# Eight places for the experts' rows, and VectorE in the first sums of the second attention

## The chip, the cores and the metric

The kernel runs on one core of a Trainium2 chip. The metric is the device time of one execution in microseconds (us). Three runs of the kernel before gave 684.99, 686.23 and 687.47 us, so the median is 686.23. The profile comes from a further execution, which took 690.83 us.

## What is computed

Sixteen sequences of 128 tokens of 256 numbers pass through two layers. Each layer is an attention on a context, and a feed-forward part behind it; each part normalises its input and adds its output to it. The feed-forward part of layer 0 routes every token to 8 of 64 experts, each of which takes at most 64 tokens:

```python
x = x + _L0_xattn_ref(_layernorm(x, axis=-1), ctx_512, ...)
x = x + _L0_ffn_ref(_layernorm(x, axis=-1), gate_w, wg, wu, wd)
x = x + _L1_xattn_ref(_layernorm(x, axis=-1), ctx_512, ctx_512)
x = x + _L1_ffn_ref(_layernorm(x, axis=-1), w_gate, w_up, w_down)

# in _L0_ffn_ref, H = 256, I = 96, E = 64 experts, K = 8 of them for a token
h = jax.nn.silu(jnp.einsum('ech,ehi->eci', inp, wg)) * jnp.einsum('ech,ehi->eci', inp, wu)
out = jnp.einsum('eci,eih->ech', h, wd)
g = out_pad[eid, slot] * (w.reshape(-1) * valid.astype(w.dtype))[:, None]
y = jnp.zeros((T, Hd), x.dtype).at[tok].add(g)
```

## The kernel before

Every engine has its own program, written out by hand in the order in which it issues; semaphores join them. A sequence of 128 tokens is a tile `X[:, b, :]` with a token per partition, for b = 0 to 15. The program has four stages: first attention with routing, experts, second attention, second feed-forward part.

**Scatter.** In the first attention GpSimd sends each normalised token, with its weights and its number, from one of four buffers `XR[:, r, :]` to a table `sent` in HBM, by indirect DMAs (line 1668). The last of them are issued at the end of this stage. Then `XR` is not used any more.

**Experts.** They come in pairs, j = 0 to 31, with 128 rows of `sent` each. The rows of a pair are loaded by `rows_in` on ScalarE's DMA queue (line 1509) into `XG[:, j % RING, :]`, with `RING = 4`. Four loads are issued ahead; the load of pair j + 4 is issued when the rows of pair j are transposed and its hidden rows are ready. TensorE's turn j is: products of pair j + 1 with its weights (`expert_up`, line 694), transpose of the hidden rows of pair j (`expert_turn`, line 701), transpose of the expert rows of pair j + 2 (`expert_rows`, line 679), output of pair j (`expert_down`, line 709). VectorE copies the output to one of six buffers `OS` (line 1133), and GpSimd adds it by an indirect DMA with addition (`add`, line 1717) to one of three tables `summed[q]`, q = j % 3. Add j waits for the one before it in the same table, and VectorE's copy for add j - 6. The weights of 24 pairs lie in "rooms", which are parts of tiles that stand idle; rooms 20 to 23 are in `MID`. SyncE's queue loads them, and those of pairs 24 to 31 as pairs 0 to 7 are done (lines 338 and 339).

**The three tables are summed.** For each b, SyncE loads two halves of three tables, 6 x 256 numbers per token, into `YL[:, u]` with u = b % 2, in `NV` (`sums_in`, line 409). GpSimd's `total` adds them in three steps, 768, 256 and 256 wide (lines 1729 to 1731), the last of which writes `X[:, b, :]` and signals `x2_ready`.

**Second attention.** VectorE's step `attend1(b)` takes statistics of row tile b + 3 (lines 1196 to 1203), waits for GpSimd's power -0.5 of the variance, the rsqrt (`root`, line 1652), normalises the tile to `xq` (line 1224) and splits it in parts for the bfloat16 products (lines 1231, 1237, 1248); between these it takes the maxima of scores (line 1160) and splits them (lines 1219 to 1241). GpSimd's `queries1` writes the other parts (lines 1751 to 1757), and its `add_outputs` adds the attention to `X` (line 1744). TensorE turns the parts (line 735) and computes scores (lines 753 and 771). The first steps, b = -3 to 1, are written ahead of the loop.

Of the kernel before, what the change touches and what calls it, by code (L numbers as in the profile page):

```python
# [28 lines left out]
RING = 4  # L29
# [6 lines left out]
AGAIN = 8  # L36
# [38 lines left out]
def build(nc, x, ctx, fold, gate_t, wgu, wd, w1, w2, consts, out):  # L75
    es = ExitStack()
    with es:
# [63 lines left out]
        XG = sb("XG", [128, RING, XT])  # L141
# [33 lines left out]
        YL = NV[:, 0:2 * 2 * NSUM * D].rearrange("p (u q d) -> p u q d", u=2, q=2 * NSUM)  # L175
# [55 lines left out]
        dve_own = sem("dve_own"); act_own = sem("act_own"); pool_own = sem("pool_own")  # L231
# [24 lines left out]
        added = [sem(f"added{q}") for q in range(NSUM)]; zero_ready = sem("zero_ready"); tok_ready = sem("tok_ready"); blank_ready = sem("blank_ready")  # L256
# [4 lines left out]
        w12_moved = sem("w12_moved"); w2_cleared = sem("w2_cleared"); wsum_ready = sem("wsum_ready")  # L261
# [12 lines left out]
        yl_in = [sem("yl_in0"), sem("yl_in1")]; x2_ready = sem("x2_ready")  # L274
# [15 lines left out]
        def parts_of(part, n, k):  # L290

            return CB[part][:, :, :].rearrange("p b (j k d) -> p (b j) k d", k=2, d=DH)[:, :, k, :].unsqueeze(
                2).to_broadcast([128, B * 4, n, DH])

# [15 lines left out]
        def _(sp):  # L310
# [21 lines left out]
            def weights_in(j):  # L332

                if j < NW:
                    signal = ld_rooms[[first <= j < end for first, end in groups].index(True)]
                else:
                    signal = ld_again[(j - NW) % AGAIN]
# [4 lines left out]
            sp.wait_ge(blank_ready, 1)  # L342
# [5 lines left out]
            sp.wait_ge(zero_ready, 1)  # L348
# [74 lines left out]
            for q in range(NSUM):  # L423
                sp.wait_ge(added[q], len(range(q, NPE, NSUM)) * 16)
            for b in range(7):
                sums_in(b, b % 2)
            for b in range(4, B):
                if b + 3 < B:
                    sums_in(b + 3, (b + 3) % 2)
# [10 lines left out]
        def _(pe):  # L440
# [162 lines left out]
            def route_places(b, u):  # L603
# [3 lines left out]
                if isinstance(b, int) and b == 1:  # L607
                    pe.wait_ge(wsum_ready, 1)
# [66 lines left out]
            def expert_rows(j, u):  # L675

                pe.wait_ge(ring_in[j % RING], j // RING * 16 + 16)
                for c in range(2):
                    last = nc.tensor.transpose(bank[u][:, c * 128:c * 128 + 128], XG[:, j % RING, c * 128:c * 128 + 128],  # L679
# [3 lines left out]
            def expert_up(j, u):  # L683
# [6 lines left out]
                else:  # L690
                    pe.wait_ge(ld_again[(j - NW) % AGAIN], (j - NW) // AGAIN * 32 + 32)
# [226 lines left out]
        def _(dve):  # L918
# [13 lines left out]
            nc.vector.tensor_copy(XG[:, 0, XW:XT], CO[:, C_NONE:C_NONE + 1]).then_inc(blank_ready, 1)  # L932
# [179 lines left out]
            def hidden(j):  # L1112
# [3 lines left out]
                nc.vector.tensor_scalar(SI[:, j:j + 1], XG[:, v, XW:XT], CO[:, C_HALF:C_HALF + 1], None, ALU.add)  # L1116
                for e in range(2):

                    w = XG[64 * e:64 * e + 64, v, j * 2 + D + e:j * 2 + D + e + 1]
# [61 lines left out]

            def attend1(b, u):
# [10 lines left out]
                if query:  # L1193
                    dve.wait_ge(x2_ready, b + 4)
# [55 lines left out]
            for b in range(-3, 2):  # L1250
# [99 lines left out]
        def _(act):  # L1350
# [21 lines left out]
            pieces = [(w, c, W1F[:, (c * 2 + w) * F1:(c * 2 + w) * F1 + F1]) for c in range(2) for w in range(2)]  # L1372
            pieces += [(2, c, W2F[:, c * FT * D // 2:(c + 1) * FT * D // 2]) for c in range(2)]
# [4 lines left out]
            def weight_sums(first):  # L1378

                act.wait_ge(w12_moved, 16 + 16 * FT)  # L1380
                for n in range(first, first + 3):
                    w, c, piece = pieces[n]
                    nc.scalar.activation(scratch[:, 0:piece.shape[-1]], piece, ACT.Abs,
                                         accum_out=wsum[:, w, c:c + 1]).then_inc(act_own, 1)
                    act.wait_ge(act_own, n + 1)
# [85 lines left out]
            act.sem_inc(wsum_ready, 1)  # L1471
# [36 lines left out]
            def rows_in(j):  # L1508
                nc.scalar.dma_start(XG[:, j % RING, :],
# [110 lines left out]
        def _(pool):  # L1620
# [104 lines left out]
            def total(b, u):  # L1725

                pool.wait_ge(yl_in[u], b * (8 * NSUM) + (16 * NSUM - 8 * NSUM * u))
                hold(pool)
                ch.link(nc.gpsimd.tensor_tensor(YL[:, u, 0:3, :], YL[:, u, 0:3, :], YL[:, u, 3:6, :], ALU.add))  # L1729
# [157 lines left out]
```

## Time and profile before

| | |
|---|---|
| median of three runs | 686.23 us (684.99 to 687.47) |
| profiled execution | 690.83 us, its span 689.0 us |
| TensorE busy | 555.4 us (81%), mean granted clock 0.922 |
| VectorE busy | 467.2 us (68%) |
| ScalarE busy | 404.7 us (59%) |
| GpSimd busy | 363.8 us (53%) |
| DMA | 89.72 MB, mean 130 GB/s |
| experts, from the first row load to the last add's landing | 337.2 to 428.7 us |
| second attention, from the first sum on | from 434.3 us |

Times inside the profile are counted from the span's start. PE is TensorE, PEld its weight load, DVE VectorE, ACT ScalarE, POOL GpSimd, SP SyncE; a name with q is the queue or sequencer of that engine. In a timeline a row gives start, duration, engine, line, operation, output and input, and in brackets the idle time ahead of it with what ended it.

### The profile page before, as it was taken

Reading aid. Unit: us, or ns where it says so; the run is one execution under the profiler, and the core shown is the slowest. Engines: PE = TensorE matmul, PEld = TensorE weight load, DVE = VectorE, ACT = ScalarE, POOL = GpSimd, SP = SyncE. Lnnn points to the kernel's source line nnn. Section 1 sums busy time; section 2 is a strip of 40 time slices with the busy share of each in tenths; the row PEclk is TensorE's granted clock in tenths of the full one; section 3 lists DMA queues with packets and bytes.
Section 4 is the critical chain, followed back from the end, with each engine's and each line's share of the span. In section 5 each row is a group of like instructions: output and inputs, shape, how many; then the busy total and the mean of one; then the engine's idle time right before and its main releaser. Section 6 shows DMA issues by size and latency. Waiting matters only on the chain.

```text
span 689.0 us, 13778 instructions
## 1 busy us (share of the span) xinstructions
PE 555.4 (81%) x4162; PEld 385.1 (56%) x4162; DVE 467.2 (68%) x1380; ACT 404.7 (59%) x1092; POOL 363.8 (53%) x478
## 2 busy tenths in 40 slices
PE   5996889998989999784568993167888889969886
PEld 4885677777767877553434551143555445435554
DVE  1246577778878776645334664197999999859995
ACT  1246776885656666523322441136888888858886
POOL 3410136665655666676334775776776674134441
PEclk9999999999999999897776998558999999989999
DMA  9859999612008140036599886525433300000001
GB/s 330 312 190 222 249 378 302 188 53 74 30 21 251 32 115 15 9 95 182 163 283 245 138 150 119 172 95 157 147 102 116 115 23 12 1 1 24 30 30 38
DMA packets 68418, 89.72 MB, mean 130 GB/s; under 512 B 11443, under 2 KB 57165, under 8 KB 67984
## 3 DMA queue, kind: packets, MB, share of 16 engines
q1 hardware_dynamic: 53008, 74.32, 35.8%
q0 software_dynamic: 10752, 9.51, 7.6%
q10 hardware_dynamic: 4608, 5.26, 2.7%
q8 instruction: 26, 0.43, 0.3%
q14 instruction: 24, 0.20, 0.1%
HBM read 54.78 MB, written 50.02 MB: 152 GB/s over the span
## 4 chain that ended last, share of the span: by engine, by line
POOL 12%; DVE 10%; PE 9%; issue 9%; DMA 7%; ACT 4%; POOLq 1%; DVEq 1%; SPq 0%; ACTq 0%
DMA XG<-sent 5%; POOL NV L1729 4%; PE PS L694 2%; DVE nm L1160 2%; PE PS L709 2%; POOL NV L1730 2%; POOL X L1744 1%; POOL rstd L1652 1%; POOL sent L1668 1%; POOL X L1731 1%; PE PS L679 1%; PE PS L771 1%; ACT P L1550 1%; PE PS L868 1%; DMA summed<-OS,SI 1%
## 5 line engine op out<-in xcount | busy, mean ns | idle before, releaser
L1668 POOL DMA_INDIRECT sent<-XR,where x128 | 135.3, 1057 | 42.5 <-issue 39.5
L1412 ACT ACTIVATE P<-PS,nmx 128x128 f32<-128x128 f32 x256 | 90.9, 379 | 21.8 <-DVE nmx L981 21.8
L1550 ACT ACTIVATE P<-PS 128x512 f32<-128x512 f32 x128 | 72.6, 598 | 13.6 <-PE PS L771 11.8
L1160 DVE TENSOR_REDUCE nm<-PS 128x8 f32<-128x1024 f32 x64 | 77.7, 1215 | 1.9 <-PE PS L753 1.6
L1717 POOL DMA_INDIRECT summed<-OS,SI x32 | 49.9, 1559 | 39.6 <-DVE OS L1133 20.5
L531 PE MATMUL PS<-xnT,NV 128*128 128x128 f32 x512 | 61.4, 279 | 0.8 <-ACT xnT L1399 0.8
L531 PEld LDWEIGHTS PS<-xnT,NV 128*128 128x128 f32 x512 | 60.2, 195 | 2.8 <-issue 1.0
L582 PE MATMUL PS<-NV,MID 128*128 128x256 f32 x256 | 61.4, 384 | 0.0
L1412 ACT ACTIVATION_READ_ACCUMULATOR P<-PS,nmx 128x1 f32 x256 | 55.8, 218 | 0.0
L771 PE MATMUL PS<-WOW 120*128 120x512 bf16 x128 | 47.9, 396 | 6.0 <-ACT P L1550 3.1
L1652 POOL TENSOR_TENSOR rstd<-veps,negroot 128x1 f32<-128x1 f32 x48 | 27.4, 570 | 47.1 <-DVE veps L956 41.5
L1534 ACT COPY WOW<-PS 96x1024 bf16<-96x1024 bf16 x32 | 31.8, 1000 | 31.1 <-PE PS L735 31.1
L981 DVE TENSOR_REDUCE nmx<-PS 128x4 f32<-128x512 f32 x64 | 40.9, 683 | 12.5 <-PE PS L543 12.3
L582 PEld LDWEIGHTS PS<-NV,MID 128*128 128x128 f32 x256 | 46.4, 190 | 5.2
L559 PE MATMUL PS<-CO,P 128*128 128x128 f32 x256 | 37.1, 283 | 12.5 <-ACT MID L1406 6.6
L753 PE MATMUL PS<-WOW 96*128 96x256 bf16 x256 | 42.5, 293 | 3.9 <-DVE nm L1160 2.6
L570 PE MATMUL PS<-MID,VD 128*64 128x512 f32 x128 | 35.4, 676 | 11.4 <-issue 8.7
L1681 POOL TENSOR_TENSOR rstd<-veps,negroot 128x1 f32<-128x1 f32 x16 | 10.1, 633 | 62.5 <-DVE veps L956 62.5
L1419 ACT COPY MID<-PS 128x512 f32<-128x512 f32 x32 | 18.8, 589 | 40.5 <-PE PS L559 40.5
L735 PE MATMUL PS<-identb,FAB 128*96 128x128 bf16 x256 | 21.3, 232 | 25.1 <-POOL FAB L1757 22.7
L543 PEld LDWEIGHTS PS<-KK,MID 64*128 64x128 f32 x512 | 31.3, 188 | 17.7 <-issue 17.5
L974 DVE TENSOR_TENSOR P<-P,rden 128x1024 f32<-128x1024 f32 x32 | 39.2, 1225 | 1.1
(243 smaller groups left out, 1297.9 us busy)
## 6 DMA issues: line engine op xcount, KB each, us to landing
NV<-summed SPq DMA_DIRECT2D x48, 256.0 KB, 3.2
summed<-YS SPq DMA_DIRECT2D x2, 4224.0 KB
sent<-XG SPq DMA_DIRECT2D x1, 5136.0 KB, 33.5
XG<-sent ACTq DMA_DIRECT2D x32, 160.5 KB, 3.6
WOW<-wgu SPq DMA_DIRECT2D x8, 384.0 KB, 4.9
WOW<-turned SPq DMA_DIRECT2D x16, 192.0 KB, 4.3
WOW<-fold SPq DMA_DIRECT2D x3, 992.0 KB, 14.0
FAB<-wgu SPq DMA_DIRECT2D x6, 384.0 KB, 7.7
```

Of the source, the lines that this page charges most:

```text
L531: last = mm(bank[4 + q][:, p * 128:p * 128 + 128], N[:, c, q * 4 + p, :], xnT[:, u, c, :], start=(c == 0), stop=(c == 1))
L559: last = nc.tensor.transpose(bank[4 + par][:, p * 128:p * 128 + 128], P[:, u, q * 8 + par * 4 + p, :], identf)
L582: last = mm(bank[6][:, 0:D], cT[:, q, p * 128:p * 128 + 128], V[:, q * 4 + p, :], start=(q + p == 0), stop=(q * 4 + p == NP0 - 1))
L753: last = mm(bank[j % 2 * 2 + g // 2][:, g % 2 * 256:g % 2 * 256 + 256], QT[0:KR1, u, j // 2, g, j % 2, :], KT[0:KR1, r, j::4, :], start=Tr ...
L771: mm(bank[4 + kv % 2], KT[0:KM1, r, key_at(kv), :], QT[0:KM1, u, kv // 4, :, kv // 2 % 2, :], start=True, stop=True).then_inc(b_psum, 1)
L974: nc.vector.tensor_tensor(P[:, u, q * 8:q * 8 + 8, :], P[:, u, q * 8:q * 8 + 8, :], rden[:, u, q * 8:q * 8 + 8].unsqueeze(2).to_broadcast( ...
L981: ins = nc.vector.tensor_reduce(nmx[:, u, q * 8 + k * 4:q * 8 + k * 4 + 4], bank[q * 2 + k][:, :].rearrange("p (h l) -> p h l", h=4), AX.X ...
L1160: nc.vector.tensor_reduce(nm[:, w, j * 8:j * 8 + 8], PS[:, j % 2 * 2:j % 2 * 2 + 2, :].rearrange("p a (k t) -> p (a k) t", t=128), AX.X, A ...
L1412: ins = nc.scalar.activation(P[:, u, h, :], bank[h // 4][:, (h % 4) * 128:(h % 4) * 128 + 128], ACT.Exp, bias=nmx[:, u, h:h + 1], accum_ou ...
L1550: nc.scalar.activation(PE1[:, kv, :], bank[4 + kv % 2], ACT.Exp, scale=SCALE1).then_inc(e_ready, 1)
L1668: nc.gpsimd.indirect_dma_start(sent, bass.IndirectOffsetOnAxis(ap=where[:, r, k:k + 1], axis=0), XR[:, r, :], None, bounds_check=E * CAP - ...
L1717: nc.gpsimd.indirect_dma_start(summed[j % NSUM], bass.IndirectOffsetOnAxis(ap=SI[:, j:j + 1], axis=0), OS[:, j % OUTS, :], None, bounds_ch ...
```

## The change

It has two parts. First, `RING` is 8: the places are the four of `XG` and the four scatter buffers `XR`. Eight loads are issued ahead, and pair j + 8 is asked for in turn j. Second, VectorE sums rows 0, 1 and 2 ahead of its steps -3, -2 and -1, rows 0 and 1 from two buffers of their own in `MID` (`YF`), row 2 from `YL[0]`. GpSimd starts with row 3, and its sums of rows 4 and 6 stand between the two halves of a query's steps. SyncE loads rows 0 and 1 table by table as the last three adds land, and rows 2 and 3 without a wait; the load of row 4 waits for the statistics of row 2. Besides, some semaphores are merged: weights of pairs 24 to 31 are waited for two by two, and the sums of weights are counted by one semaphore. The core of the diff:

```diff
-RING = 4
+RING = 8
...
-AGAIN = 8
+AGAIN = 4
...
-        XG = sb("XG", [128, RING, XT])
+        XG = sb("XG", [128, 4, XT])
+        EXPERT_ROWS = [XG[:, r, :] for r in range(4)] + [XR[:, r, :] for r in range(4)]
...
+        YF = [MID[:, u * 2 * NSUM * D:(u + 1) * 2 * NSUM * D].rearrange("p (q d) -> p q d", q=2 * NSUM)
+              for u in range(2)]
...
-            def sums_in(b, u):
-
-                since(sp, x2_ready, b - 1)
+            def sum_in(b, q):
+
+                YB, signal = (YF[b], yl_first[b]) if b < 2 else (YL[b % 2], yl_in[b % 2])
+                sp.dma_start(YB[:, 2 * q:2 * q + 2, :], sums[q][b * S:b * S + S, :, :]).then_inc(signal, 16)
+
+            def sums_in(b):
+
+                if b == 4:
+                    sp.wait_ge(var_ready, B + 3)
+                if b > 4:
+                    sp.wait_ge(x2_ready, b - 4)
                 for q in range(NSUM):
-                    sp.dma_start(YL[:, u, 2 * q:2 * q + 2, :],
-                                 sums[q][b * S:b * S + S, :, :]).then_inc(yl_in[u], 16)
+                    sum_in(b, q)
...
-            for q in range(NSUM):
+            for j in range(NPE - NSUM, NPE):
+                q = j % NSUM
                 sp.wait_ge(added[q], len(range(q, NPE, NSUM)) * 16)
-            for b in range(7):
-                sums_in(b, b % 2)
+                for b in range(2):
+                    sum_in(b, q)
+            for b in range(2, 7):
+                sums_in(b)
...
-                    pe.wait_ge(ld_again[(j - NW) % AGAIN], (j - NW) // AGAIN * 32 + 32)
+                    pe.wait_ge(ld_again[(j - NW) // 2], 64)
...
+            def total(b, Y, signal):
+
+                dve.wait_ge(signal, 16 * NSUM)
+                hold(dve)
+                link(nc.vector.tensor_tensor(Y[:, 0:3, :], Y[:, 0:3, :], Y[:, 3:6, :], ALU.add))
+                link(nc.vector.tensor_tensor(Y[:, 0, :], Y[:, 0, :], Y[:, 1, :], ALU.add))
+                link(nc.vector.tensor_tensor(X[:, b, :], Y[:, 0, :], Y[:, 2, :], ALU.add))
...
-                    dve.wait_ge(x2_ready, b + 4)
+                    since(dve, x2_ready, b + 1)
...
-            for b in range(-3, 2):
+            for b in range(-3, -1):
+                total(b + 3, YF[b + 3], yl_first[b + 3])
+                attend1(b, b % 2)
+            total(2, YL[0], yl_in[0])
+            for b in range(-1, 2):
                 attend1(b, b % 2)
...
-                nc.scalar.dma_start(XG[:, j % RING, :],
+                nc.scalar.dma_start(EXPERT_ROWS[j % RING],
...
             values1(0, 0)
-            total(0, 0)
-            for b in range(3):
-                total(b + 1, (b + 1) % 2)
-                root(b + B, b % 2)
-                queries1(b, b % 2)
+            for b in range(2):
+                root(b + B, b)
+                queries1(b, b)
+            total(3, 1)
+            root(B + 2, 0)
+            queries_cast(2, 0)
             total(4, 0)
-            for b in range(2):
-                attend1(b, b % 2)
+            queries_rest(2, 0)
+            total(5, 1)
+            root(B + 3, 1)
+            values1(1, 1)
+            queries_cast(3, 1)
+            total(6, 0)
+            queries_rest(3, 1)
+            values1(2, 0)
+            add_outputs(0)
+            root(B + 4, 0)
+            queries1(4, 0)
```

GpSimd's order at the start of the second attention. `NV` holds the loaded sums, `FAB` the parts of a query. Before:

```order
L1737 COPY V<-CT 128x8x8
L1729 TENSOR_TENSOR NV<-NV 128x768 [waits yl_in0]
L1730 TENSOR_TENSOR NV<-NV 128x256 [waits pool_own]
L1731 TENSOR_TENSOR X<-NV 128x256 [waits pool_own]
L1729 TENSOR_TENSOR NV<-NV 128x768 [waits yl_in1]
L1730 TENSOR_TENSOR NV<-NV 128x256 [waits pool_own]
L1731 TENSOR_TENSOR X<-NV 128x256 [waits pool_own]
L1652 TENSOR_TENSOR rstd<-veps,negroot 128x1 [waits var_ready]
L1751 CAST FAB<-xq 128x32x8 [waits xq_ready]
```

After, in the same place:

```order
L1762 COPY V<-CT 128x8x8
L1677 TENSOR_TENSOR rstd<-veps,negroot 128x1 [waits var_ready]
L1776 CAST FAB<-xq 128x32x8 [waits xq_ready]
L1776 CAST FAB<-xq 128x32x8
L1782 CAST FAB<-xq 128x32x8 [waits xr_ready]
```

The sums of rows 0 and 1 no longer stand ahead of the first rsqrt. GpSimd's order further on, after the change, from the rsqrt of row 2:

```order
L1677 TENSOR_TENSOR rstd<-veps,negroot 128x1 [waits var_ready]
L1776 CAST FAB<-xq 128x32x8 [waits xq_ready]
L1776 CAST FAB<-xq 128x32x8
L1754 TENSOR_TENSOR NV<-NV 128x768 [waits yl_in0]
L1755 TENSOR_TENSOR NV<-NV 128x256 [waits pool_own]
L1756 TENSOR_TENSOR X<-NV 128x256 [waits pool_own]
L1782 CAST FAB<-xq 128x32x8 [waits xr_ready]
L1785 TENSOR_TENSOR FAB<-xq,FAB 128x32x8 [waits xm_ready]
```

The sum of row 4 now stands between a query's casts and its rest, where it stood behind them.

VectorE's order at the same place, after the change; before it, the rows of lines 1202 to 1204 were not there:

```order
L1202 TENSOR_TENSOR MID<-MID 128x768
L1203 TENSOR_TENSOR MID<-MID 128x256
L1204 TENSOR_TENSOR X<-MID 128x256
L1220 BN_STATS st<-X 128x6
L1226 BN_AGGR mv<-st 128x2
L1227 TENSOR_SCALAR veps<-mv 128x1
L1248 TENSOR_SCALAR xq<-X,mv,rstd 128x256
L1255 CAST FAB<-xq 128x32x8
L1261 TENSOR_TENSOR xq<-xq,FAB 128x4x8x8
L1272 CAST FAB<-xq 128x32x8
L1202 TENSOR_TENSOR MID<-MID 128x768
```

Each of VectorE's first three row tiles is now summed by VectorE itself, right ahead of its statistics (for row 2 a maximum stands between).

## Rows read from the trace of the kernel before

**Rows 1.** Waits of 337 to 425 us: who waited for whom, total us, times, longest.
```profile
PE PS L679 <- DMA XG<-sent: 14.0, 8, 4.1
```

**Rows 2.** Timeline of TensorE in the expert stage, turns 2, 11, 12 and 31, and stalls.
```profile
348.41 0.31 PE L701 MATMUL PS<-CO,HH 128*96 128x128 f32 x1
352.83 0.69 PE L679 MATMUL PS<-CO,XG 128*128 128x128 f32 x2 [4.11 <-DMA XG<-sent]
...
380.80 0.31 PE L701 MATMUL PS<-CO,HH 128*96 128x128 f32 x1
...
382.70 0.31 PE L701 MATMUL PS<-CO,HH 128*96 128x128 f32 x1
...
398.95 0.44 PE L679 MATMUL PS<-CO,XG 128*128 128x128 f32 x2 [0.72 <-DMA XG<-sent]
...
415.43 0.44 PE L679 MATMUL PS<-CO,XG 128*128 128x128 f32 x2 [1.05 <-DMA XG<-sent]
...
420.28 0.31 PE L701 MATMUL PS<-CO,HH 128*96 128x128 f32 x1
```

**Rows 3.** The chain that ended last, 318 to 400 us: start, us, what.
```profile
344.75 8.04 DMA XG<-sent
```

**Rows 4.** Windows: busy us of each engine, granted clock, DMA share, GB/s.
```profile
352.00:376.00 24.00, 19.13 (x109) 9.73 (x111) 9.22 (x42) 6.15 (x22) 10.60 (x7) 0.73 1.04 280
376.00:380.00 4.00, 4.00 (x21) 2.10 (x23) 1.32 (x6) 1.25 (x4) 1.78 (x2) 0.50 0.48 84
...
384.00:416.00 32.00, 28.50 (x240) 16.61 (x236) 21.07 (x96) 13.06 (x48) 25.36 (x17) 1.00 0.90 152
```

**Rows 5.** DMA queues from 352 to 376 us: packets, MB, share.
```profile
q1 hardware_dynamic: 1913, 4.36, 56.5%
q0 software_dynamic: 1146, 1.04, 28.4%
q10 hardware_dynamic: 1132, 1.29, 19.2%
```

**Rows 6.** Timeline of GpSimd, second attention: first sum, rsqrt of row 0, attention output.
```profile
434.31 1.79 POOL L1729 TENSOR_TENSOR NV<-NV 128x768 f32<-128x768 f32 x1 [8.63 <-DMA NV<-summed]
...
441.03 0.57 POOL L1652 TENSOR_TENSOR rstd<-veps,negroot 128x1 f32<-128x1 f32 x1
...
477.68 0.73 POOL L1744 TENSOR_TENSOR X<-X,OA 128x256 f32<-128x256 f32 x1 [1.46 <-DVE OA L1169]
```

**Rows 7.** Timeline of VectorE: queries of rows 1, 2, 3, a steady one, one cast.
```profile
448.18 0.41 DVE L1224 TENSOR_SCALAR xq<-X,mv,rstd 128x256 f32<-128x256 f32 x1 [4.02 <-POOL rstd L1652]
...
455.62 0.41 DVE L1224 TENSOR_SCALAR xq<-X,mv,rstd 128x256 f32<-128x256 f32 x1 [0.59 <-POOL rstd L1652]
...
464.04 1.68 DVE L1219 CAST M<-nm 128x32 bf16<-128x32 f32 x1
467.92 0.41 DVE L1224 TENSOR_SCALAR xq<-X,mv,rstd 128x256 f32<-128x256 f32 x1 [2.19 <-POOL rstd L1652]
...
517.66 0.41 DVE L1224 TENSOR_SCALAR xq<-X,mv,rstd 128x256 f32 x1 [0.32 <-POOL rstd L1652]
```

**Rows 8.** Timeline of ScalarE's queue: the first four row loads.
```profile
337.23 1.79 ACTq L1509 DMA_DIRECT2D XG<-sent  x4
```

**Rows 9.** Line 1717, the adds of results: from issue to landing.
```profile
DMA to landing us min/median/max: 3.7/4.2/8.8
```

**Rows 10.** The chain that ended last, from the last add to the first sum.
```profile
423.80 4.86 DMA summed<-OS,SI
...
429.65 4.49 DMA NV<-summed
```

**Rows 11.** DMA issues of the page: count, KB each, median us to landing.
```profile
NV<-summed SPq DMA_DIRECT2D x48, 256.0 KB, 3.2
```

**Rows 12.** Line 974: VectorE's product of two inputs in SBUF, duration ns.
```profile
L974 DVE TENSOR_TENSOR P<-P,rden x32: 1224/1225/1227, 51.6 to 287.5; 128x1024 f32<-128x1024 f32 x32
```

**Rows 13.** Line 1219: VectorE's cast of maxima, duration ns min/median/max.
```profile
L1219 DVE CAST M<-nm x16: 181/182/1684, 454.8 to 600.8; 128x32 bf16<-128x32 f32 x16
```

More of the change, by code:

```diff
@@ L173, in build @@
         OS = sb("OS", [128, OUTS, D])
-        YL = NV[:, 0:2 * 2 * NSUM * D].rearrange("p (u q d) -> p u q d", u=2, q=2 * NSUM)
+        YL = [NV[:, u * 2 * NSUM * D:(u + 1) * 2 * NSUM * D].rearrange("p (q d) -> p q d", q=2 * NSUM)
+              for u in range(2)]
+        YF = [MID[:, u * 2 * NSUM * D:(u + 1) * 2 * NSUM * D].rearrange("p (q d) -> p q d", q=2 * NSUM)
+              for u in range(2)]
         YS = sb("YS", [128, 2, D])
@@ L255, in build @@
         hT_ready = sem("hT_ready"); down_psum = sem("down_psum"); os_ready = sem("os_ready")
-        added = [sem(f"added{q}") for q in range(NSUM)]; zero_ready = sem("zero_ready"); tok_ready = sem("tok_ready"); blank_ready = sem("blank_ready")
+        added = [sem(f"added{q}") for q in range(NSUM)]; zero_ready = sem("zero_ready"); tok_ready = sem("tok_ready");
         sum_begun = sem("sum_begun"); idx_ready = sem("idx_ready")
@@ L293, in parts_of @@
                 2).to_broadcast([128, B * 4, n, DH])
+        pieces = [(w, c, W1F[:, (c * 2 + w) * F1:(c * 2 + w) * F1 + F1]) for c in range(2) for w in range(2)]
+        pieces += [(2, c, W2F[:, c * FT * D // 2:(c + 1) * FT * D // 2]) for c in range(2)]
         def hold(eng):
@@ L607, in route_places @@
                 if isinstance(b, int) and b == 1:
-                    pe.wait_ge(wsum_ready, 1)
+                    pe.wait_ge(abs_summed, len(pieces))
                     mm(bank[7][:, D + E:D + E + 6], ones[:, :], wsum[:, :, :].rearrange("p w c -> p (w c)"),
@@ L678, in expert_rows @@
                 for c in range(2):
-                    last = nc.tensor.transpose(bank[u][:, c * 128:c * 128 + 128], XG[:, j % RING, c * 128:c * 128 + 128],
+                    last = nc.tensor.transpose(bank[u][:, c * 128:c * 128 + 128], EXPERT_ROWS[j % RING][:, c * 128:c * 128 + 128],
                                                identf)
@@ L1115, in hidden @@
                 dve.wait_ge(ring_in[v], j // RING * 16 + 16)
-                nc.vector.tensor_scalar(SI[:, j:j + 1], XG[:, v, XW:XT], CO[:, C_HALF:C_HALF + 1], None, ALU.add)
+                nc.vector.tensor_scalar(SI[:, j:j + 1], EXPERT_ROWS[v][:, XW:XT], CO[:, C_HALF:C_HALF + 1], None, ALU.add)
                 for e in range(2):
-                    w = XG[64 * e:64 * e + 64, v, j * 2 + D + e:j * 2 + D + e + 1]
+                    w = EXPERT_ROWS[v][64 * e:64 * e + 64, j * 2 + D + e:j * 2 + D + e + 1]
                     nc.vector.tensor_scalar(wslot[64 * e:64 * e + 64, u, :], w, 0.5, None, ALU.mult)
@@ L1370, in a1_of @@
                                bank[p % 2][0:KC, 0:256]).then_inc(fold_a1_out, 1)
-            pieces = [(w, c, W1F[:, (c * 2 + w) * F1:(c * 2 + w) * F1 + F1]) for c in range(2) for w in range(2)]
-            pieces += [(2, c, W2F[:, c * FT * D // 2:(c + 1) * FT * D // 2]) for c in range(2)]
             a1_of(0)
@@ L1383, in weight_sums @@
                     nc.scalar.activation(scratch[:, 0:piece.shape[-1]], piece, ACT.Abs,
[L1384 to L1385 removed]
+                                         accum_out=wsum[:, w, c:c + 1]).then_inc(abs_summed, 1)
+                    act.wait_ge(abs_summed, n + 1)
             def weights_rounded(first):
@@ L1758, in queries1 @@
                                         ALU.subtract).then_inc(q6_ready, 1)
+            def queries1(b, u):
+                queries_cast(b, u)
+                queries_rest(b, u)
             def attend1(b, u):
```

27 lines of the change are left out of this document (13 added, 14 removed).

## Prediction, written before the changed kernel was run

> **What bounds the kernel now.** I read the chain that ended last first, then the waits of the expert stage, then the timelines of the places that it names. On the chain the largest single item is a load of expert rows, and the largest of an engine are GpSimd's sums at the start of the second attention. The two halves of the change meet just these.
>
> In the expert stage TensorE waits 14.0 us in 8 places for a load of `XG` [rows 1]. Turn j transposes the hidden rows of pair j, then the expert rows of pair j + 2 ("rows j + 2" here). The reader should see that turn 2 has its first transpose at 348.41 and that the one of rows 4 comes at 352.83 [rows 2], since the load was issued at 344.75 and landed 8.04 us later [rows 3]. With a ring of 4 places rows j + 4 are asked for in turn j and needed two turns on. From turn 11 (380.80) to turn 12 (382.70) a turn takes 1.90 us [rows 2], and that is TensorE's and ScalarE's own loop: later stalls are only 0.72 and 1.05 us [rows 2]. Turn 31 has its transpose at 420.28 [rows 2].
>
> The loads are slow because the DMA engines are full. From 352 to 376 they move 280 GB/s at a busy share of 1.04; right behind, from 376 to 380, they move 84 GB/s, and in the steady part 152 [rows 4]. In those 24 us the weights (q1) take 4.36 MB, the adds of results (q0) 1.04 MB and the expert rows (q10) 1.29 MB [rows 5], so one load of 0.16 MB per 3.0 us.
>
> In the second attention GpSimd's first sum begins at 434.31, when the row's data have landed, and its rsqrt for row 0 runs at 441.03 behind the sums of rows 0 and 1, 3.36 us each [rows 6]. VectorE waits for such an rsqrt 0.59 us at row 2 (455.62) and 2.19 us at row 3 (467.92), there behind the sums of rows 4 and 5 [rows 7]. In the steady turns it waits only 0.32 us [rows 7]: the loop is VectorE's, and what is won ahead of it stays won.
>
> **Part 1: 8 places.** No instruction is added; four row loads move ahead. They are issued at once on ScalarE's queue, behind the first four, and scatters are done by then, so `XR` is free. ScalarE issues four in 1.79 us [rows 8]; its first copy, which now stands behind eight, is late by about 0.3 us: +0.3.
>
> Rows 4 to 7 are now asked for by 341 and come in among the weights by about 351, against 352.8 for rows 4 alone. So turns 3, 4 and 5 run at 1.90 us from 348.41. Turn 6 needs rows 8, which were asked for at 344.75 and should land at about 354. From there the queue of rows always has work, and gets what it got: one load per 3.0 us, as long as weights are under way. How long that is follows from the bytes. Weights left at 352 are 4.36 MB and the 0.64 MB that the four early loads displace, 5.0 MB. By 381, 29 us at 280 GB/s carry 8.1 MB: 5.0 of weights, 9.7 row loads (1.56 MB) and 12.7 adds of 0.13 MB (1.66 MB), 8.2 together. So the full phase ends at about 381, and rows 17 have landed, which lets turn 15 run. Before, turn 15 came at 380.80 + 4 x 1.90 = 388.4. That is -7.4. From there both run at 1.90, except that the two stalls of 0.72 and 1.05 us go, since a load may now take six turns, 11.4 us, where the worst took 8.04 [rows 3]: -1.8.
>
> What is late next is the add. Add j waits for add j - 3, and VectorE's copy for add j - 6. An add lands after 4.2 us in the median and 8.8 at worst [rows 9], so three in flight allow a turn per 1.5 us, at worst per 3.1.
>
> **Part 2: the hand-over.** The last add is issued at 423.80 and lands 4.86 us later; then come all three loads of row 0, the last of which takes 4.49 us from its issue [rows 10]. Now only one of the three is left for row 0 by then. Loads of this kind take 3.2 us in the median [rows 11], so the data are there at 431.9. But four loads, 1 MB, now run beside the last adds; I give 0.8 us for it (at nothing it is 0, and at the worst add of [rows 9] it is 4): 432.7, against 434.31.
>
> **Part 3: VectorE's sums.** It gets nine instructions. An operation of two inputs in SBUF takes it 1.225 us at 1024 wide [rows 12], and a 256-wide operation takes it 0.41 [rows 7], so 768 wide is an estimated 0.96, and a total 0.96 + 0.41 + 0.41 + gaps = 1.9 us; GpSimd's takes 3.4. VectorE: total of row 0, 1.9; statistics (three short instructions) an estimated 0.95; GpSimd's rsqrt, idle and waiting, 0.6; the query's steps 1.65: 437.8. Total of row 1 to 439.7, statistics, rsqrt: the normalised row 1 starts at about 441.2, before at 448.18 [rows 7]. Its steps and a maximum take 2.7, total of row 2 1.9, the four maxima and what stands between them 4.5: row 2 starts at 451, before 455.62.
>
> Now the blocking. While GpSimd's 768-wide add ran, VectorE's 32-wide cast took 1.68 us instead of 0.18 [rows 7, 13], so the two can shut each other out. VectorE's total of row 2 now lies beside GpSimd's last query step of row 1 and its total of row 3. Each engine then waits for the other's instruction in turn: +0.6 for row 1's total and +1.7 for row 2's, and row 2 starts at 453.3. Against this stands that VectorE's 1024-wide operation always took 1.225 us, also beside GpSimd's rsqrt [rows 12], but that instruction reads one element; the cast, blocked beside the very sum, is the nearer row, and I take the blocked value, with the free one as the other end. The Trainium skill (SBUF — State Buffer, Who interferes with whom) says that a VectorE instruction with two SBUF inputs contends with a GpSimd instruction that reads SBUF, for its whole length. By that rule the value is the blocked one; by the 1024-wide row it is the free one.
>
> GpSimd then: the load of row 4's sums waits for row 2's statistics (451.9), and lands 0.1 + 0.9 + 3.2 us later, 456.1. From there total 3.4, the query's rest 1.1, total of row 5 3.4, rsqrt 0.6: row 3 starts on VectorE at 464.6, before at 467.92. So parts 2 and 3 give -3.3 (free: -5.5). The rest is hidden: row 6's sum stands where GpSimd waited for VectorE's output, and the wait there was 1.46 us [rows 6]. Everything behind row 3 hangs on its query as before. The merged semaphores and the other order of waits in weight loads cost nothing: these weights land ten turns ahead of their use.
>
> **Sum.** +0.3 - 7.4 - 1.8 - 3.3 = -12.2 us. The profiled execution, 690.83 us for a span of 689.0, would be 678.6. The median of the runs shown is 686.23, 4.6 lower. I take the same -12.2 from it and predict for the median, **674.0 us**.
>
> **Rivals.**
> *The DMA engines hand nothing over.* If early rows only push other transfers back one for one, then at 376 as many adds are done as before. What is won is the weak stretch behind it (376 to 384), 3 us, and the two stalls: 0.3 - 3.0 - 1.8 - 3.3 = -7.8, 678.4. For: a share of 1.04. Against: the weights that are under way then are needed from turn 20 on only, so they are free to give way. The Trainium skill (DMA: Bandwidth & Descriptors, Issuing engines are not separate DMA queues) says that transfers of all engines run on the same 16 DMA engines and interleave. This is that rule; the full share agrees.
> *TensorE's own rate.* If rows always come in time, turn 31 is at 348.41 + 28 x 1.90 + 1.3 = 402.9 against 420.28, -17.4; with +0.3 and -3.3, -20.4: 665.8. Against it: 3.0 us per load in the full phase.
> *Slower: the adds become the bound.* More row loads in flight make every add land as late as the worst one. Then a turn takes (8.8 + 0.4)/3 = 3.07 us, 31 of them 95 us against the 76.8 from add 0 (347.04) to the last: +18, with -3.3, +15: 701. It decides from 2.58 us per turn, an add of 7.3 us. Against: 4.2 in the median [rows 9].
> *The attention gives nothing.* VectorE's totals are blocked again and again, or the late load of row 4 eats the lead: part 3 is 0, and -8.9 remains: 677.3. It would show as row 3's query no nearer to the last add than before, 44.1 us from its issue.
>
> **Chances.** The forecast 0.46, no hand-over 0.22, TensorE's rate 0.14, no gain in the attention 0.12, adds the bound 0.03; 0.03 is left for what I don't see, on the slow side. A measurement of this kernel tells 0.3% (2 us) from no change. Faster by more than that: 0.93; within: 0.03; slower: 0.04. The likeliest case alone runs from 671 (free adds) to 677. The range takes in the no-hand-over case with a little more hand-over cost, and half of the way to TensorE's rate: **667 to 681**.
>
> **What would show it.** In the profile after: TensorE's wait for rows near 3 to 8 us, in short pieces between 355 and 381, and none behind; the turn at 381 about number 15; the DMA engines at 280 GB/s until about 381, then 150; VectorE's 768-wide add at 0.96 us, and some of its 256-wide ones, or GpSimd's, late; row 3's query 3 us nearer to the last add. I am wrong if the rows are late all the same, if the copy of results waits for adds, or if VectorE waits for row 4's or 5's sum longer than 2.2 us.

## The result

The changed kernel takes **682.19 us** (median of 6, 680.11 to 684.59) against 685.42 us for the kernel before (684.69 to 687.47): ratio 0.9947, 95% interval 0.9926 to 0.9967. A later comparison gave 0.9919 (0.9887 to 0.9951). It is faster, but by 3 to 6 us and not by 12.2; 674.0 is missed by 8 us, and the range, 667 to 681, by 1.2. The profiled execution of after has a span of 680.7 us against 689.0, so this pair of profiles shows 8.3 us less. Why a pair shows 8.3 and the medians 3 is half of what had to be found out.

**The waits of the expert stage.** The first row is of 336 to 420 us, the two others of 344 to 420; columns are us in total, times, longest.

```profile
PE PS L695 <- DMA XG<-sent: 4.7, 2, 4.3
...
DVE OS L1149 <- DMA summed<-OS,SI: 16.0, 16, 3.4
...
POOL summed L1742 <- DMA summed<-OS,SI: 13.7, 21, 4.8
```

TensorE's waits for rows [rows 1] are gone but for those of the first loads. In their place VectorE's copy of results waits 16.0 us for adds to land, and GpSimd's next add 13.7 us: what the prediction named as a sign of being wrong.

**TensorE's turns**, transposes of the hidden rows of pairs 2, 10, 11, 12, 16 and 31:

```profile
347.43 0.32 PE L717 MATMUL PS<-CO,HH 128*96 128x128 f32 x1
...
362.63 0.31 PE L717 MATMUL PS<-CO,HH 128*96 128x128 f32 x1
366.55 0.32 PE L717 MATMUL PS<-CO,HH 128*96 128x128 f32 x1 [1.95 <-DVE HH L1140]
369.75 0.45 PE L717 MATMUL PS<-CO,HH 128*96 128x128 f32 x1 [1.04 <-DVE HH L1140]
...
380.51 0.32 PE L717 MATMUL PS<-CO,HH 128*96 128x128 f32 x1
...
408.38 0.31 PE L717 MATMUL PS<-CO,HH 128*96 128x128 f32 x1
```

Up to turn 10 a turn takes 1.90 us, TensorE's own rate, where 3.0 us were forecast from turn 6 on. Then it stalls on VectorE, which stands at its copy. Turn 16 comes at 380.51 (forecast: turn 15 at 381), and turn 31 at 408.38 instead of 420.28 [rows 2]: TensorE did win 11.9 us.

**The last adds on GpSimd** did not:

```profile
404.20 1.55 POOL L1742 DMA_INDIRECT summed<-OS,SI  x1 [0.30 <-DMA summed<-OS,SI]
406.06 1.55 POOL L1742 DMA_INDIRECT summed<-OS,SI  x1 [0.30 <-DMA summed<-OS,SI]
...
417.94 1.55 POOL L1742 DMA_INDIRECT summed<-OS,SI  x1 [0.30 <-issue]
```

The last copy is made at 409.83, the last add issued at 417.94, 5.9 us earlier than at 423.80 [rows 10]. Of this, 1.3 us were there before the experts' first transpose (338.54 against 339.88). Adds stand 1.86 us apart, hardly closer than the turns (1.90), so a lag made early stays.

**The DMA engines**: windows as in [rows 4], then queues from 352 to 376 us as in [rows 5], with the adds issued there (median us to landing).

```profile
352.00:376.00 24.00, 19.71 (x147) 11.30 (x147) 11.96 (x55) 7.97 (x29) 9.80 (x7) 0.86 1.09 304
376.00:380.00 4.00, 3.10 (x26) 1.92 (x28) 2.71 (x13) 1.43 (x5) 2.82 (x3) 1.00 0.99 228
384.00:416.00 32.00, 23.40 (x196) 13.41 (x192) 20.95 (x84) 10.67 (x39) 26.01 (x17) 0.95 0.84 131
```

```profile
q1 hardware_dynamic: 1905, 4.41, 57.9%
q0 software_dynamic: 1113, 1.02, 26.6%
q10 hardware_dynamic: 1599, 1.83, 24.5%
...
summed<-OS,SI POOLq DMA_INDIRECT x7, 8.6
```

Rows get 1.83 MB in 24 us instead of 1.29, a load per 2.1 us. In these 24 us weights give up nothing (4.41 against 4.36 MB), and adds get 1.02 against 1.04 MB: the gain is the higher rate, 304 against 280 GB/s, and none of it reaches the adds. The weights gave way only ahead of this window: from 340 to 352 the queue q1 moves 2.50 MB instead of 2.88, and the rows get 1.06 instead of 0.45. An add issued from 352 to 376 lands after 8.6 us. The line of the same view for the kernel before:

```profile
summed<-OS,SI POOLq DMA_INDIRECT x7, 6.3
```

So with eight row loads in flight an add takes 2.3 us longer to land than with four.

**Hand-over and second attention**, VectorE and GpSimd:

```profile
426.77 0.96 DVE L1202 TENSOR_TENSOR MID<-MID 128x768 f32<-128x768 f32 x1 [13.44 <-DMA MID<-summed]
...
440.58 1.91 DVE L1204 TENSOR_TENSOR X<-NV 128x256 f32<-128x256 f32 x1
...
459.91 0.41 DVE L1248 TENSOR_SCALAR xq<-X,mv,rstd 128x256 f32<-128x256 f32 x1 [4.51 <-POOL rstd L1677]
```

```profile
440.23 1.98 POOL L1754 TENSOR_TENSOR NV<-NV 128x768 f32<-128x768 f32 x1
...
451.52 1.80 POOL L1754 TENSOR_TENSOR NV<-NV 128x768 f32<-128x768 f32 x1 [3.16 <-DMA NV<-summed]
```

The first sum starts 8.83 us behind the last add's issue (before: 10.51). VectorE's 768-wide add takes the estimated 0.96 us. The last add of row 2's total takes 1.91 us instead of 0.42 beside GpSimd's sum, which is the blocking that was forecast. The Trainium skill (SBUF — State Buffer, Who interferes with whom) tells of one port pair that VectorE and GpSimd lock against each other; these two rows agree. GpSimd waits 3.16 us for row 4's data, and VectorE 4.51 us for the rsqrt of row 3 behind it (before 2.19 [rows 7]). Row 3's query stands 41.97 us behind the last add, before 44.12.

### The profile page after: what moved, and what is told of

Same layout as the page of the kernel before. It is cut to its first block, busy times and chain, and to the rows that moved or that the text cites. A ratio compares the mean times of both kernels' runs of the same rounds, so it can differ in the third digit from the quotient of the medians.

```text
span 680.7 us, 13774 instructions
## 1 busy us (share of the span) xinstructions
PE 549.9 (81%) x4162; PEld 383.8 (56%) x4162; DVE 474.4 (70%) x1389; ACT 404.3 (59%) x1092; POOL 356.1 (52%) x469
## 3 DMA queue, kind: packets, MB, share of 16 engines
q10 hardware_dynamic: 4608, 5.26, 2.6%
## 4 chain that ended last, share of the span: by engine, by line
DVE 12%; DMA 12%; issue 11%; POOL 10%; PE 3%; ACT 2%; DVEq 1%; POOLq 1%; SPq 0%; ACTq 0%
DMA summed<-OS,SI 10%; POOL NV L1754 3%; DVE nm L1176 2%; POOL X L1769 1%; POOL rstd L1677 1%; POOL NV L1755 1%; POOL sent L1693 1%; PE PS L884 1%; DMA NV<-summed 1%; DVE M L1265 1%; DVE WOW L1194 1%; DVE st L1345 1%; DMA MID<-summed 1%; DVE FAB L1272 1%; PE PS L787 1%
## 5 line engine op out<-in xcount | busy, mean ns | idle before, releaser
L1575 ACT ACTIVATE P<-PS 128x512 f32<-128x512 f32 x128 | 72.6, 598 | 11.8 <-PE PS L787 9.9
L997 DVE TENSOR_REDUCE nmx<-PS 128x4 f32<-128x512 f32 x64 | 40.8, 682 | 13.0 <-PE PS L559 12.7
L586 PE MATMUL PS<-MID,VD 128*64 128x512 f32 x128 | 34.0, 651 | 10.6 <-issue 9.3
```

The costliest lines, as they stand in the source:

```text
L997: ins = nc.vector.tensor_reduce(nmx[:, u, q * 8 + k * 4:q * 8 + k * 4 + 4], bank[q * 2 + k][:, :].rearrange("p (h l) -> p h l", h=4), AX.X ...
L1575: nc.scalar.activation(PE1[:, kv, :], bank[4 + kv % 2], ACT.Exp, scale=SCALE1).then_inc(e_ready, 1)
```

## Experiments

Four marks are read in the one profile of each kernel: **stretch**, from TensorE's first transpose of expert rows to the issue of the last add; **hand-over**, from there to the first 768-wide sum; **query 3**, from that sum to VectorE's normalised row 3 ("third query" in the expectations, "fourth" for row 4); **rest**, from that sum to the end of the last instruction. Times are medians; each ratio is to the kernel before in the same comparison.

| kernel | us | ratio (95% interval) | stretch | hand-over | query 3 | rest |
|---|---|---|---|---|---|---|
| before, first profile | 685.42 | | 83.9 | 10.51 | 33.61 | 252.9 |
| before, again | 686.36 | 1.0003 (0.9977 to 1.0028) | 78.1 | 10.78 | 33.62 | 252.0 |
| after | 682.19 | 0.9947 (0.9926 to 0.9967) | 79.4 | 8.83 | 33.14 | 252.2 |
| after, again | 681.23 | 0.9919 (0.9887 to 0.9951) | 78.6 | 8.91 | 32.65 | 251.2 |
| 8 places alone | 683.52 | 0.9951 (0.9928 to 0.9973) | 78.2 | 8.83 | 33.48 | 252.2 |
| sums alone | 684.69 | 0.9962 (0.9938 to 0.9986) | 82.6 | 9.77 | 32.90 | 252.0 |
| after, weights paced | 678.37 | 0.9895 (0.9866 to 0.9923) | 77.6 | 8.31 | 33.12 | 251.1 |
| before, weights paced | 686.78 | 1.0010 (0.9985 to 1.0034) | 81.0 | 10.30 | 33.64 | 252.0 |
| after, third place | 679.60 | 0.9900 (0.9871 to 0.9929) | 79.0 | 8.92 | 30.19 | 248.7 |
| and rsqrt first | 679.31 | 0.9912 (0.9880 to 0.9945) | 79.3 | 9.11 | 28.79 | 250.9 |
| after, fewer weights | 671.79 | 0.9807 (0.9772 to 0.9842) | 67.7 | 9.66 | 32.35 | 251.5 |
| before, fewer weights | 677.11 | 0.9872 (0.9842 to 0.9902) | 72.8 | 11.40 | 33.65 | 253.2 |
| after, plain writes | 671.57 | 0.9794 (0.9766 to 0.9822) | 69.3 | 9.38 | 32.21 | 250.7 |
| best: paced and third place | 675.94 | 0.9867 (0.9842 to 0.9893) | 76.7 | 8.62 | 30.19 | 247.5 |

### The two kernels again

No edit.

> The kernel before, unchanged, against itself: a second profile of it, and the size of what a comparison of two equal kernels shows. The profile that the sum was made against had an execution of 690.83 us where the median is 685.4. Theory 1 (that execution was slow by chance in the expert stage, so the 8 places won less than the two profiles show): this profile has a span 3 to 5 us under 689.0, and the last add is issued 3 to 5 us earlier than at 423.80 while the second attention, from there on, takes as long. Theory 2 (it was slow all over, by the clock): the span is shorter by pieces of every stage. Theory 3 (all executions with the profiler are slow by 4 us): the span is 689 again. The ratio should be 1.000 within 0.002.

> The changed kernel, unchanged, once more on the same chip as its parts. Ratio 0.995 again (682 us). Its last add should be issued within 1 us of 417.94, and VectorE's third query within 1 us of 42.0 us behind it; if the last add moves by 3 us or more from profile to profile, then the expert stage has a spread of its own and a single pair of profiles can't size it.

The second profile of the kernel before has a span of 683.0 us, 6.0 less. Windows, then GpSimd's last add:

```profile
352.00:376.00 24.00, 18.09 (x128) 9.46 (x130) 10.54 (x48) 7.31 (x25) 11.45 (x8) 0.93 1.05 291
```

```profile
418.43 1.63 POOL L1717 DMA_INDIRECT summed<-OS,SI  x1 [0.30 <-issue]
```

Theory 1 holds as to the place: the last add comes 5.4 us earlier, and hand-over and rest are those of the first profile within 1 us. As to the cause, part of theory 2 holds, inside this stage. From turn 2 to turn 11 the two executions differ by 4.5 us. The windows of just these turns, first profile, then second:

```profile
348.41:380.80 32.39, 24.24 (x138) 12.41 (x136) 11.92 (x56) 7.89 (x27) 14.19 (x10) 0.74 0.96 251
```

```profile
348.74:376.63 27.89, 19.03 (x138) 9.90 (x136) 11.86 (x56) 7.80 (x27) 14.03 (x10) 0.94 1.04 288
```

Here the columns behind the length are the busy us of TensorE, its weight loads, VectorE, ScalarE and GpSimd, then the granted clock, DMA share and GB/s. TensorE does the same 138 records of matmuls in both. It is busy 24.24 us at a mean granted clock of 0.74 in the first, and 19.03 us at 0.94 in the second; for rows it waits 8.1 and 8.7 us. So the 4.5 us lie in TensorE's own work at the lower of its two clocks, and not in waits for rows. In the first profile it stood at 0.50 (1.2 GHz) from 372 to 380, and the weak 84 GB/s from 376 to 380 come with a TensorE that is busy for the whole 4.00 us [rows 4]. Why the clock stayed down in one execution and not in the other is open. In the changed kernel the clock was low too at times (0.53 from 368 to 372), but there the adds end last. Against this second profile the changed kernel wins nothing in the stretch: 10 adds are issued by 376 and 12 by 381 in both. With 4 places the stretch spreads from 78.1 to 83.9 us (four profiles with all the weights), with 8 from 76.7 to 79.4 (seven). The kernel before ran from 683.98 to 690.42 us in 28 runs of this comparison, the changed one from 679.43 to 683.51 in 6. The repeat of after has its last add at 418.11 and row 3's query 41.56 us behind it, as expected; its ratio is lower than expected, with overlapping intervals.

### Each half alone

```diff
 8 places alone, against before
-RING = 4
+RING = 8
-        XG = sb("XG", [128, RING, XT])
+        XG = sb("XG", [128, 4, XT])
+        EXPERT_ROWS = [XG[:, r, :] for r in range(4)] + [XR[:, r, :] for r in range(4)]
 sums alone, against after
-RING = 8
+RING = 4
```

> The kernel before with the 8 places alone (and the weight loads' semaphores merged, which makes room for four more). Theory A (the places move the rows in time, and GpSimd's adds then bound the stage): turn 31 near 408 and the last add near 418, between 5 and 6 us earlier than in the first profile of the kernel before; time 680 to 682. Theory B (the real gain of the places is small, since the median of the change is only 3.2 us under the median before, and the attention took 2 to 3 of it): 684 to 685. Theory C (the forecast's sum for this part, -8.9): 676.5.

> The changed kernel with 4 places again: VectorE's sums and the hand-over alone. Theory A (this half gives what its profile says, the third query 2.2 us nearer to the last add and the fourth 3.2): 682.2 to 683.2. Theory B (it gives nothing behind the 4 places, since GpSimd's sum of row 4 waits for its load and the rest was hidden): 685 to 686. Theory C (the forecast's sum, -3.3): 682.1; A and C are not told apart by the time, but by the rows of the fourth query.

With 8 places alone the last add is at 418.06, theory A's place; the time, 683.5, lies between A and B. The kernel before was slower in this comparison (687.10) than in the first (685.42), so the ratio of 0.9951 would be 682.1 on the base that both theories started from. The profile's stretch, 78.2 us, is 5.7 shorter than in the first profile of the kernel before and no shorter than in the second; only the hand-over is shorter than in both. Of the forecast's -8.9 for this half, 3.4 us (0.49%) are there. The sums alone give 2.6 us (0.38%; interval 1 to 4 us), in the profile 0.7 to 1.0 in the hand-over and 0.7 at query 3. Theory A's time, 682.2 to 683.2, was too good, and so was its row 3: the query comes 42.67 us behind the last add, 1.5 to 1.7 us nearer and not 2.2. The halves overlap in the hand-over: 8 places alone shorten it to 8.83 us, as much as both do. There the four loads of keys are issued 4.97 us ahead of the last add, with 4 places 1.65 us. That they collide with the adds and sums is the likely reason, but was not tried apart.

### Pacing the weights

```diff
-            for r in range(20, NW):
-                weights_in(r)
-            for j in range(NPE - NW):
-                sp.wait_ge(down_psum, j + 1)
-                weights_in(j + NW)
+            for j in range(20, NPE):
+                sp.wait_ge(down_psum, (j - 20) * 2 + 1)
+                weights_in(j)
```

> The changed kernel with the twelve late weight pairs (20 to 31) asked for one by one, pair 20 + k when turn 1 + 2k is done, where they had been asked for at once or as soon as their place was free. In the changed kernel they fill the DMA engines from 338 to 376, adds then land late (copy and add wait 16.0 and 13.7 us for them), and GpSimd, whose adds stand 1.86 us apart against turns of 1.90, never makes up the lag of 8 us. Theory A (the adds are late because the weights fill the engines): TensorE and the adds both keep 1.90 us a turn from the start, turn 31 comes near 404 and the last add near 406 to 409, 9 to 12 us earlier than 418; time 669 to 674. Theory B (an add is late in itself, whatever else moves: three in flight, one landing per 2 to 3 us as soon as rows are in time): the last add stays at 415 or later, time 679 to 682. Theory C (weights asked for late come late): TensorE waits for WGU from turn 20 on, time 680 or more.

> The kernel before (4 places, GpSimd's sums) with the same pacing of the weights. Theory A (the loads of rows were late because of the weights alone): a row load lands in 2.5 to 3.6 us, so TensorE runs at 1.90 us a turn with 4 places too, last add near 407 to 410, time 673 to 677: most of what 8 places were to give. Theory B (4 places are too few even then, since a load has to land within two turns, 3.8 us): stalls stay in every other turn, last add 414 or later, 681 or more.

Both theories A fall. Theory B of the paced kernel has the last add right (415.49), but its time, 679 to 682, is missed by 0.6 us. In this kernel the windows from 352 to 376 still show 294 GB/s at a share of 1.08 (from 340 to 352 now only 202 GB/s at 0.75), and from 340 to 424 an add lands after 5.5 us in the median, in after 4.8. The stretch is 77.6 us, 1 to 2 less; the ratio is 0.9895 against 0.9919 and 0.9947, and in the profile the stage also begins 0.7 to 1.7 us earlier, which is no effect of the edit. With 4 places pacing gives nothing (1.0010), as theory B had it. The intervals of the paced kernel and of after overlap, so its gain of 2 to 4 us is likely and not shown. The weights' timing is worth little; their amount was tried next.

### Taking load off the DMA engines

```diff
 fewer weights, against after (in before the same)
-            for j in range(NPE - NW):
-                sp.wait_ge(down_psum, j + 1)
-                weights_in(j + NW)
...
-                else:
-                    pe.wait_ge(ld_again[(j - NW) // 2], 64)
 plain writes, against after
-                    bounds_check=2 * YR - 1, oob_is_err=True, compute_op=ALU.add).then_inc(added[j % NSUM], 16)
+                    bounds_check=2 * YR - 1, oob_is_err=True).then_inc(added[j % NSUM], 16)
```

> The changed kernel without the loads of the weights of pairs 24 to 31 (4.7 MB; these pairs are computed with the weights of pairs 0 to 7, which are still in the places). In four profiles with 8 places the stretch from TensorE's first transpose to the last add is 77.6 to 79.4 us, whether the weights are paced or not, and between 340 and 426 packets hold the 16 DMA engines for 30 to 34 us (adds), 15 to 17 (rows) and 26 to 32 (weights, keys, sums). Theory A (the stage is bound by the DMA engines' time, which neither more places nor pacing lowers): 4.7 MB less at 290 to 310 GB/s is 15 to 16 us of their time less, so that the next limit shows, GpSimd's and TensorE's 1.86 to 1.90 us a turn: the stretch falls to 66 to 69 us, time 670 to 673. Theory B (the add itself is the bound, three in flight and a landing of 4 to 8 us each): it stays at 75 or more, time 678 or more.

> The same left out of the kernel before, with its 4 places (pairs 24 to 31 computed with the weights of pairs 0 to 7). Theory A (with the DMA engines relieved a row load lands within two turns, so 4 places are as good as 8): the stretch from the first transpose to the last add is 66 to 71 us instead of 78 to 84, time 673 to 677. Theory B (a ring of 4 limits by the latency of a load, whatever else moves): 74 or more, time 679 or more.

> The changed kernel with GpSimd's 32 adds turned into plain writes of the same rows to the same places (a token's later result replaces an earlier one in the same table; the sums are left out). Theory A (the adds' packets are dear, 110 to 120 ns for 1 KB against 57 to 62 ns for 1.3 KB of a row load, because each reads what it adds to): a packet takes 60 to 80 ns, the adds hold the engines for 17 to 23 us instead of 33, and the stretch from the first transpose to the last add falls from 78 to 66 to 70 us, time 670 to 674. Theory B (the price lies in GpSimd's issue, 1.55 us and 0.3 of gap): packets are shorter, but the stretch stays within 2 us of 78, time 679 to 682.

The DMA queues from 340 to 424 us (packets, MB, share of the 16 engines' 84 us), first of after, then with fewer weights, then with plain writes. The queue q1 carries weights, keys and the first sums; the sooner the stage ends, the more of the sums' loads fall within these 84 us (12 are issued in the last two, 8 in after):

```profile
q0 software_dynamic: 4608, 4.20, 42.1%
q1 hardware_dynamic: 4682, 8.96, 34.6%
q10 hardware_dynamic: 4175, 4.76, 18.4%
```

```profile
q0 software_dynamic: 4608, 4.20, 43.9%
q1 hardware_dynamic: 4737, 6.28, 23.9%
q10 hardware_dynamic: 3940, 4.49, 17.3%
```

```profile
q1 hardware_dynamic: 6962, 11.15, 42.3%
q10 hardware_dynamic: 4230, 4.83, 20.0%
q0 software_dynamic: 1536, 4.20, 14.1%
```

In after the three queues hold the engines for 95.1% of these 84 us. The largest is not the weights: 4.20 MB of adds take 42.1%, 35.4 us, while 8.96 MB on q1 take 34.6%. Without 4.7 MB of weights the stretch is 67.7 us, 11 less, and the turns keep TensorE's 1.90 us, the adds GpSimd's 1.86: theory A. An add issued from 352 to 376 lands after 4.3 us, not 8.6. With 4 places it is 72.8 us, between the theories: relieved engines give 5.3 us against the second profile of the kernel before (11 against the first, with its low clock), and 4 places cost 5 us of their own: a wait of 2.93 us for rows in turn 2, behind which TensorE's clock is 0.60 for 4 us, and one of 1.23 us later. So the 8 places are worth 5 us when nothing else is short.

The plain writes land at A's time and stretch (671.57 us, 69.3), but the step that A gave was wrong. Their packets do not get shorter in time, there are a third as many for the same bytes (1,536 against 4,608), and the queue holds the engines for 11.8 us. GpSimd's issue is cheaper too:

```profile
394.92 0.97 POOL L1742 DMA_INDIRECT summed<-OS,SI  x1 [0.30 <-issue]
```

0.97 us where an add takes 1.55. So this kernel changes two things, and bounds the price of adding against writing from above: 9 to 10 us of the stretch. The trace shows both. A write issued from 352 to 376 still lands after 6.6 us, and by number 15 the writes are 5.1 us ahead of the adds of after, counted from the first transpose. The other 5.0 us are won behind it, where the writes stand 1.27 us apart and make up their lag, which adds at 1.86 us cannot. Whether a fourth table, with four adds in flight, would help was not tried. The Trainium skill (DMA: Bandwidth & Descriptors, Issuing engines are not separate DMA queues) says that transfers of all engines run on the same 16 DMA engines. The kernel with fewer weights agrees: it takes no work from GpSimd or TensorE, and the stretch falls by 11 us.

### The second attention

```diff
 a third place in MID, for row 4
-              for u in range(2)]
+              for u in range(3)]
...
+                if b == 4:
+                    YB, signal = YF[2], yl_first[0]
...
                 if b == 4:
-                    sp.wait_ge(var_ready, B + 3)
+                    sp.wait_ge(yl_first[0], 16 * NSUM)
...
-            total(4, 0)
+            total(4, 0, YF[2])
 rsqrt first, besides
-            total(5, 1)
             root(B + 3, 1)
             values1(1, 1)
             queries_cast(3, 1)
+            total(5, 1)
             total(6, 0)
```

> The changed kernel with a third place for sums in the part of MID that lies idle, for row 4, whose load then waits for nothing but the load of row 0. In the changed kernel GpSimd waited 3.16 us for it and VectorE 4.51 us for the rsqrt behind it. Theory A (that load is what ate the lead): row 4's sum starts near 448.4 (relative to the last add 30.5 us instead of 33.6), row 3's query stands 38.5 to 39.3 us behind the last add instead of 41.6 to 42.0, time 2 to 3 us lower, 678 to 679.5. Theory B (row 5's load is late next, or GpSimd's own work is the bound): the query moves by 1 us or less, time within 1 us of the changed kernel's.

> As the kernel with the third place, and besides GpSimd's rsqrt of row 3 and its first two casts now stand ahead of its sum of row 5 and not behind it (3.4 us). Theory A (what VectorE waits for is the order on GpSimd): row 3's query 37.3 to 38.3 us behind the last add, at the point where VectorE has its own work done, and the fourth 10 us behind it: 1 to 1.5 us less than with the third place alone, 677 to 678.5. Theory B (the wait comes back one row later, for row 5's sum): the third query is early, the fourth or fifth not, and the time is that of the third place alone.

With the third place, GpSimd's sum of row 4 and VectorE's query of row 3:

```profile
449.72 1.80 POOL L1760 TENSOR_TENSOR MID<-MID 128x768 f32<-128x768 f32 x1
```

```profile
458.35 0.41 DVE L1250 TENSOR_SCALAR xq<-X,mv,rstd 128x256 f32<-128x256 f32 x1 [1.22 <-POOL rstd L1679]
```

Theory A holds: the wait for the load is gone, the one for the rsqrt is 1.22 us, query 3 comes 39.11 us behind the last add, and 2.5 to 3.5 us stay won to the end (rest 248.7). The time is 679.60, 0.1 above A's range. So the late load of row 4 had eaten all that VectorE's sums were to win behind the hand-over. With the rsqrt first, query 3 is 1.4 us earlier still, but row 5's comes 61.18 us behind the last add instead of 58.67, and the rest is 2.2 us longer: theory B, one or two rows later. The time is the same.

### Both that helped

The edits of the paced kernel and of the third place together.

> The changed kernel with both that helped: the weights paced, and the third place for row 4's sum. If their gains add: the stretch from the first transpose to the last add 77 to 78 us, row 3's query 38.9 to 39.3 us behind the last add, time 675.5 to 677.5, ratio 0.985 to 0.988. If the pacing's gain was chance (its stretch was only 1 us shorter, and its stage began 1.6 us earlier): 678.5 to 680.

```profile
416.28 1.55 POOL L1742 DMA_INDIRECT summed<-OS,SI  x1 [0.30 <-issue]
```

```profile
455.09 0.41 DVE L1248 TENSOR_SCALAR xq<-X,mv,rstd 128x256 f32<-128x256 f32 x1 [1.38 <-POOL rstd L1677]
```

It takes **675.94 us** (675.79 to 677.46), ratio 0.9867: faster than both kernels, and below every run of the changed one. The stretch (76.7) and row 3's query (38.81 us behind the last add) stand where the two gains together would put them, 0.3 and 0.1 us better than expected.

## Why the prediction was wrong

- **The working base.** The sum was made against a profiled execution of 690.83 us and then taken off the median, 686.23. The prediction saw the 4.6 us between them and passed over them. In the very stage of which part 1 was to win, the stretch is 83.9 us in that profile and 78.1 in the next, and 4.5 us of this are TensorE's clock, 0.74 against 0.94 for the same turns. What is gained on turns at a low clock need not be there in other executions. The pair of profiles shows 8.3 us (1.3 ahead of the stage, 4.5 in the stretch, 1.7 in the hand-over, 0.8 behind it), the two comparisons 3.6 and 5.6 (0.53% and 0.81%).
- **Part 1, the hand-over from weights to rows (-7.4).** This is the step that failed: with the stalls and the later copy the stretch was to be 8.9 us shorter, and it is 4.5 shorter against the first profile, not at all against the second. "So the full phase ends at about 381, and rows 17 have landed, which lets turn 15 run" came true for TensorE (turn 16 at 380.51), though rows came every 2.1 us and not every 3.0. What was wrong is that turn 31 was taken as the end. The bytes argument gave the adds 12.7 places between 352 and 381; 9 were issued, before 8. By 381 16 results were copied and 12 on their way: four turns were waiting. "What is late next is the add ... three in flight allow a turn per 1.5 us" used the median of the whole stage, 4.2 us. In the full phase an add takes 8.6 us, so three in flight pass one per 2.9 us. Reading the phase alone would not have told this: in the trace of the kernel before it is 6.3 us there, below the 7.3 at which adds become the bound, and 2.3 come with the four more row loads in flight. The rival that had the adds as the bound named the mechanism and this threshold, but put 0.03 on it, and its price, +15, supposed such adds for the whole stage: they last 30 us, and the kernel before had issued as few by 376 (9 in its first profile, 10 in its second, 10 in after).
- **The rival of no hand-over** was the nearest: at 376 after has issued 10 adds, before 9. That its sum, -7.8, stands beside the pair's 8.3 is in part luck, since 1.3 of the 8.3 lie ahead of the stage, and its 3.0 us of "weak stretch" were in part TensorE at the clock of 0.50, which the second profile does not have. The forecast preferred the bytes argument because the weights were "free to give way". From 352 on they did not (4.41 against 4.36 MB); all that they gave up, 0.38 MB, came between 340 and 352.
- **The stalls (-1.8)** of the rows behind 381 did go, but from 378 on the last add hangs on GpSimd's 1.86 us per add, with about 1 us of other waits in all.
- **Part 2, the hand-over (-1.6)** was right in size: 8.83 us against 10.51. The cause was only half that: 8 places alone do the same, the early loads alone give 0.7 to 1.0.
- **Part 3 (-1.7)** was right in its mechanism and too large: 0.96 us for the wide add, blocking at row 2 (1.91 us), row 4's load behind row 2's statistics. Query 3 came at 33.14 and 32.65 us behind the first sum, forecast 31.9 (464.6 - 432.7), before 33.6: 0.5 to 1.0 us won. The load of row 4 was called the brake and priced 1.3 us too early: 24.75 us behind the first sum instead of 23.4.

The two halves give 0.49% and 0.38% alone and 0.53% and 0.81% together.

## What to carry to other kernels

Where the DMA engines are full, add up their time by queue, in share and not in bytes, before moving loads ahead: what is moved earlier makes the others land later, and the stage ends with its last store or add, not with the last turn of TensorE. A latency must be read from the phase in which it will be borne, not from the median of all, and even there it can grow with the change (4.2, 6.3 and 8.6 us here). Before a gain is sized by the turns of one profile, look at the granted clock beside them, and take a second profile of the same kernel.

## What was not expected of the hardware

- An indirect add of 4.20 MB in 32 DMAs made 4,608 packets and held the 16 DMA engines for 35.4 us; a plain indirect write of the same bytes made 1,536 and held them for 11.8 us. Its issue on GpSimd took 0.97 us against 1.55.
- From 352 to 376 the adds got 1.04 and 1.18 MB with 4 row loads in flight (two profiles) and 1.02 and 1.03 with 8, the weights 4.36 and 4.31 against 4.41 and 4.52. Only the row queue, which had more in flight, got clearly more: 1.29 and 1.47 against 1.83 and 1.90 MB.
- The same turns 2 to 11 of the same program kept TensorE busy for 24.24 us in one execution and 19.03 in another, at mean granted clocks of 0.74 and 0.94, and the stage took 5.8 us less in the second (83.9 and 78.1).
